# A graph layer with slice attention on one core: the preparation stage reordered, and the first tile's gathers moved ahead of the branch

**Profiler page.** One profiled execution on the slowest core, in us unless ns is written; L12 is line 12 of the kernel. 1 busy time (PEld: TensorE's weight loads), 2 busy tenths in 40 slices (PEclk: granted clock), 3 DMA queues, 4 the chain that ended last, 5 costly groups with the idle time before them and its releaser, 6 DMA issues. The chain is left out here.

```text
span 2521.5 us, 50237 instructions
## 1 busy us (share of the span) xinstructions
PE 2269.5 (90%) x13186; PEld 1955.2 (78%) x13186; DVE 1335.6 (53%) x3689; ACT 696.2 (28%) x2400; POOL 1683.5 (67%) x1797
## 2 busy tenths in 40 slices
PE   1368999998999999999999999999999999997999
PEld 0257888887878888888888878888888888884788
DVE  5635555555555555555555555555555555553222
ACT  5512222323323323232332333332222233221000
POOL 0067777777777777777777777777777777750730
PEclk9999999999999999999999999999999999997899
DMA  8843444444444444444444444444444444444982
GB/s 253 250 125 109 129 136 136 137 135 136 136 135 136 132 128 137 138 135 138 135 137 136 137 138 135 137 132 137 130 137 137 136 137 136 135 111 164 346 278 76
DMA packets 169181, 372.17 MB, mean 148 GB/s; under 512 B 38099, under 2 KB 86364, under 8 KB 168862
## 3 DMA queue, kind: packets, MB, share of 16 engines
q0 software_dynamic: 79968, 218.47, 30.7%
q1 hardware_dynamic: 74781, 137.09, 16.5%
q10 hardware_dynamic: 14112, 12.85, 1.5%
HBM read 304.04 MB, written 64.23 MB: 146 GB/s over the span
## 5 line engine op out<-in xcount | busy, mean ns | idle before, releaser
L1113 POOL DMA_INDIRECT a_rows<-table,a_idx x1666 | 1609.8, 966 | 511.3 <-issue 355.1
L1286 PE MATMUL ap_chunk<-a_spot,a_rows 128*128 128x96 f32 x6664 | 933.1, 279 | 138.0 <-DVE acc L1209 66.9
L1286 PEld LDWEIGHTS ap_chunk<-a_spot,a_rows 128*128 128x128 f32 x6664 | 880.6, 195 | 214.5 <-DVE acc L1209 84.1
L1209 DVE TENSOR_TENSOR acc<-acc,ap_chunk 128x192 f32 x1666 | 586.0, 352 | 772.9 <-PE ap_chunk L1286 706.3
L1301 PE MATMUL ap_acc<-w_sb,acc 128*128 128x257 f32 x3136 | 770.9, 389 | 0.0
L1301 PEld LDWEIGHTS ap_acc<-w_sb,acc 128*128 128x128 f32 x3136 | 575.7, 194 | 69.1
L785 ACT ACTIVATE s_ex<-s_lg,s_least 128x64 f32<-128x64 f32 x776 | 258.7, 334 | 155.7 <-DVE s_least L739 155.7
L776 ACT ACTIVATE s_hT<-sp_x 128x256 f32<-128x256 f32 x98 | 37.6, 383 | 711.4 <-PE sp_x L817 711.4
L1189 DVE TENSOR_TENSOR a_spot<-a_count,keys 128x384 f32<-128x384 f32 (+1 forms) x392 | 225.6, 576 | 1.0 <-issue 1.0
L848 PEld LDWEIGHTS sp_tok<-s_xn,s_sw 128*128 128x128 f32 x784 | 149.5, 191 | 64.2 <-issue 45.4
L848 PE MATMUL sp_tok<-s_xn,s_sw 128*128 128x256 f32 x784 | 186.7, 381 | 2.9 <-DVE s_sw L754 2.9
(11 more groups left out here) (161 smaller groups left out, 1234.9 us busy)
## 6 DMA issues: line engine op xcount, KB each, us to landing
mid<-s_sx SPq DMA_DIRECT2D x98, 384.0 KB, 3.1
o_sl<-mid SPq DMA_DIRECT2D x98, 384.0 KB, 5.9
a_rows<-table,a_idx POOLq DMA_INDIRECT x1666, 2.8
p_x<-in_x SPq DMA_DIRECT2D x14, 896.0 KB
table<-p_hn SPq DMA_DIRECT2D x14, 896.0 KB, 8.2
s_bs<-in_x SPq DMA_DIRECT2D x98, 128.0 KB
s_hrow<-table SPq DMA_DIRECT2D x98, 128.0 KB
out<-o_ot ACTq DMA_DIRECT2D x98, 128.0 KB, 3.9
```

The lines of the kernel that those rows point to most:

```text
L1113: pool.indirect_dma_start(out=rows[:, c, :], out_offset=None, in_=table, in_offset=bass.IndirectOffsetOnAxis(ap=idx[:, k, c:c + 1], axis=0 ...
L1209: nc.vector.tensor_tensor(a, a, p_chunk[:, c % BANKS, 0:KW].rearrange("p (a l) -> p a l", l=LOC), ALU.add).then_inc(added, 1)
L1286: e = nc.tensor.matmul(p_chunk[:, c % BANKS, h * KEYS:(h + 1) * KEYS], rows[:, c, h * P:(h + 1) * P], spot[:, c, :], start=True, stop=True)
```

**Old kernel.**

- time, median of 3 (lowest to highest): 2521.1 us (2519.36 to 2521.89)
- the profiled execution: own time, span: 2523.99 us, 2521.5 us
- busy share of the span: PE, DVE, ACT, POOL: 90%, 53%, 28%, 67%
- granted TensorE clock, mean: 0.982
- first gather issued, last gather issued: 138.8 us, 2254.8 us
- window 0 to 145 us: moved by DMA: 34.98 MB
- window 0 to 170 us: ACT `p_rows` waited for the lists' DMA: 24.2 us in 6 waits, longest 7.8 us
- same window: DVE `w_sb` waited for `p_w_last`: 6.0 us in 1 wait
- `p_w_last`, one load; `p_raw<-in_dst`, 14 loads: 1024.0 KB, median 11.6 us to landing; 119.0 KB each

**Task.**

```python
def gnn(h, weight, sl_w, sl_b, src, dst, edge_type):       # h: 12500 x 256, 212500 edges sorted by dst, 8 types
    hW = einsum('nd,rde->rne', h, weight)
    m = segment_sum(hW[edge_type, src], dst)
    deg = maximum(segment_sum(ones, dst), 1)[:, None]
    return h @ sl_w.T + sl_b + m / deg

x = x + gnn(layernorm(x), ...)
x = x + slice_attention(layernorm(x), ...)     # 8 heads, 64 slices; a token sum over all nodes, then a pass per node
```

**Modification.**

- Of the edge lists three are loaded instead of four: the shifted copy of `dst`, used to test the order, gives way to a comparison inside a row (127 pairs). The lists' landing buffer is doubled, and they are loaded two turns ahead.
- The ring of x tiles has four buffers instead of three, and SyncE issues each turn's store of the table ahead of the next loads.
- `mv`, `var`, `std`, `rstd` and `shift` have two buffers; VectorE makes `rstd` and `shift` right after `var`, and ScalarE takes the root ahead of the list conversion and copies the columns one turn later.
- The last weight row of each type was loaded spread over 128 partitions; now 8 rows are loaded to one partition, TensorE spreads them by a product with ones into PSUM, and VectorE subtracts from there in four pieces. The two loads of `w_sb` come one turn later.
- VectorE clears four of the 16 planes of the accumulator at the start, ScalarE six at the start and the rest later.
- In `main_pass` GpSimd issues the 17 gathers of the first tile before it reads the flag and branches.

```diff
-    XR = 3
+    XR = 4
-    raw = sb(scope, "p_raw", [MC, 4, 2, P], I32)
+    raw = sb(scope, "p_raw", [MC, 2, 3, 2, P], I32)
-    w_last = sb(scope, "p_w_last", [P, R, D])
+    w_last = sb(scope, "p_w_last", [1, R, D])
-    FOLD_AT = EDGE_TURNS + 1
+    FOLD_AT = EDGE_TURNS
+    CLEARED = 6
...
             def load_edges(e):
-                if e:
-                    sp.wait_ge(rows_ok, e)
-                for n, (a, shift) in enumerate(((dst, 0), (typ, 0), (src, 0), (dst, 1))):
-                    sp.dma_start(raw[:, n, :, :], edges(a, e, shift)).then_inc(raw_in, 16)
+                if e >= 2:
+                    sp.wait_ge(rows_ok, e - 1)
+                for n, a in enumerate((dst, typ, src)):
+                    sp.dma_start(raw[:, e % 2, n, :, :], edges(a, e)).then_inc(raw_in[e % 2], 16)
...
             for i in range(TURNS):
-                if i + 1 < EDGE_TURNS:
-                    load_edges(i + 1)
+                store_table(i)
                 if i + XR < TURNS:
                     load_x(i + XR)
-                store_table(i)
+                if i + 2 < EDGE_TURNS:
+                    load_edges(i + 2)
...
+                    sp.dma_start(w_last[:, :, :], w_rel[:, D - 1:D, :].rearrange("r a n -> a r n")).then_inc(last_in, 16)
...
-                if i in (4, 5):
-                    h = i - 4
+                if i in (5, 6):
+                    h = i - 5
                     sp.dma_start(w_sb[:, h, :, 0:D], ...).then_inc(rel_in, 16)
-                if i == 6:
-                    sp.dma_start(w_last[:, :, :], w_rel[:, D - 1:D, :].rearrange("r a n -> a r n").to_broadcast((P, R, D))).then_inc(rel_in, 16)
...
+            def last_rows(n):
+                dve.wait_ge(last_ps, n + 1)
+                ...
+                for h in range(DH):
+                    w = w_sb[:, h, n * R // 2:(n + 1) * R // 2, 0:D]
+                    nc.vector.tensor_tensor(w, w, p_fold[:, :, :].rearrange("p a (b d) -> p (a b) d", d=D), ALU.subtract).then_inc(rel_ok, 1)
...
+            for a in range(CLEARED, CLEARED + 4):
+                clear(a)
             for i in range(TURNS):
...
+                if i in (FOLD_AT, FOLD_AT + 1):
+                    last_rows(i - FOLD_AT)
...
+            for a in range(CLEARED):
+                clear(a)
             for i in range(TURNS):
+                deviation(i)
                 if i < EDGE_TURNS:
                     convert(i)
-                deviation(i)
                 centred(i)
-                if i < EDGE_TURNS:
-                    columns(i)
+                if 0 < i <= EDGE_TURNS:
+                    columns(i - 1)
...
+            for c in range(CPT):
+                pool.indirect_dma_start(
+                    out=rows[:, c, :], out_offset=None, in_=table,
+                    in_offset=bass.IndirectOffsetOnAxis(ap=idx[:, 0, c:c + 1], axis=0),
+                ).then_inc(gathered[c], 16)
             general = pool.value_load(flag[0:1, 0:1], min_val=0, max_val=1)
```

More of the change, by code:

```diff
@@ L150, in prepare @@
     stats = sb(scope, "p_stats", [P, TPT, 6])
[L151 to L155, removed]
+    mv = sb(scope, "p_mv", [P, 2, TPT, 2])
+    var = sb(scope, "p_var", [P, 2, TPT])
+    std = sb(scope, "p_std", [P, 2, TPT])
+    rstd = sb(scope, "p_rstd", [P, 2, TPT])
+    shift = sb(scope, "p_shift", [P, 2, TPT])
     slw = sb(scope, "p_slw", [P, DH, D])
     pick = sb(scope, "p_pick", [P, P])
-    raw = sb(scope, "p_raw", [MC, 4, 2, P], I32)
-    rows = sb(scope, "p_rows", [MC, 2, 4, 2, P])
+    raw = sb(scope, "p_raw", [MC, 2, 3, 2, P], I32)
+    rows = sb(scope, "p_rows", [MC, 2, 3, 2, P])
     key = sb(scope, "p_key", [MC, 2, 2, P])
     place = sb(scope, "p_place", [MC, 2, P])
-    junk = sb(scope, "p_junk", [MC, 2, P])
+    junk = sb(scope, "p_junk", [MC, 2, P - 1])
     ends = sb(scope, "p_ends", [MC, 3, TURNS])
@@ L201, in prepare @@
     table_out = [sem(f"table_out{b}") for b in range(2)]
-    raw_in = sem("raw_in")
+    raw_in = [sem(f"raw_in{b}") for b in range(2)]
     rows_ok = sem("rows_ok")
@@ L217, in prepare @@
     w_in = sem("w_in")
+    last_in = sem("last_in")
+    last_ps = sem("last_ps")
     tmp_ok = sem("tmp_ok")
@@ L229, in nodes, with edges @@
         return a[i * RING:(i + 1) * RING, :].rearrange("(p k) d -> p k d", k=TPT)
-    def edges(a, e, shift=0):
+    def edges(a, e):
         n = 2 * MC * P
-        return a[e * n + shift:(e + 1) * n + shift].rearrange("(e c p) -> c e p", e=2, p=P)
+        return a[e * n:(e + 1) * n].rearrange("(e c p) -> c e p", e=2, p=P)
     with nc.Block() as block:
@@ L257, in _ @@
             load_x(1)
+            load_edges(1)
             for h in range(DH):
@@ L260, in _ @@
             load_x(2)
+            load_x(3)
             for i in range(TURNS):
-                if i + 1 < EDGE_TURNS:
-                    load_edges(i + 1)
+                store_table(i)
                 if i + XR < TURNS:
                     load_x(i + XR)
-                store_table(i)
+                if i + 2 < EDGE_TURNS:
+                    load_edges(i + 2)
                 if i == 1:
@@ L278, in _ @@
                     sp.dma_start(tmp[:, :], temp.rearrange("a h b c -> (a b c) h").to_broadcast((P, H))).then_inc(w_in, 16)
-                if i in (4, 5):
-                    h = i - 4
+                if i in (5, 6):
+                    h = i - 5
                     sp.dma_start(w_sb[:, h, :, 0:D], w_rel[:, h * P:(h + 1) * P, :].rearrange("r p n -> p r n")).then_inc(rel_in, 16)
-                if i == 6:
-                    sp.dma_start(w_last[:, :, :], w_rel[:, D - 1:D, :].rearrange("r a n -> a r n").to_broadcast((P, R, D))).then_inc(rel_in, 16)
-                if i == FOLD_AT:
+                if i == EDGE_TURNS + 1:
                     sp.wait_ge(at_ok, 1)
                     sp.dma_start(starts.rearrange("(i c) -> c i", c=MC), at_i[:, :], allow_slow_non_contiguous=True).then_inc(starts_out, 16)
-                if i == FOLD_AT + 1:
+                if i == EDGE_TURNS + 2:
                     sp.wait_ge(starts_out, 16)
@@ L343, in edge_turn @@
                 nc.vector.tensor_tensor(place[:, :, :], rows[:, b, 0, :, :], start.to_broadcast((MC, 2, P)), ALU.subtract).then_inc(loc_ok, 1)
-                nc.vector.tensor_tensor(junk[:, :, :], rows[:, b, 0, :, :], rows[:, b, 3, :, :], ALU.subtract).then_inc(order_ok, 1)
+                nc.vector.tensor_tensor(junk[:, :, :], rows[:, b, 0, :, 0:P - 1], rows[:, b, 0, :, 1:P], ALU.subtract).then_inc(order_ok, 1)
                 nc.vector.tensor_copy(ends[:, 1, 2 * e:2 * e + 2], rows[:, b, 0, :, 0])
@@ L393, in fold, with clear @@
                     nc.vector.tensor_tensor(heads(wxs[:, h, :]), heads(p_small[:, :]), per_head(rtmp[:, :]), ALU.mult).then_inc(wx_ok, 1)
+            def clear(a):
+                nc.vector.memset(acc[:, a, 0:RING], 0.0).then_inc(acc_ok, 1)
+            def last_rows(n):
+                dve.wait_ge(last_ps, n + 1)
+                if n == 0:
+                    dve.wait_ge(rel_in, 16 * DH)
+                    dve.wait_ge(ones_col, 2)
+                for h in range(DH):
[3 more added lines that the diff above has]
+                clear(a)
             for i in range(TURNS):
+                b = i % 2
                 dve.wait_ge(x_in[i % XR], (i // XR + 1) * 16)
@@ L400, in _ @@
                 dve.wait_ge(stats_ok, i + 1)
+                if i >= 2:
+                    dve.wait_ge(shift_ok, i - 1)
+                    dve.wait_ge(std_ok, i - 1)
                 for k in range(TPT):
-                    e = nc.vector.bn_aggr(mv[:, k, :], stats[:, k, :])
+                    e = nc.vector.bn_aggr(mv[:, b, k, :], stats[:, k, :])
                 e.then_inc(mv_ok, 1)
                 dve.wait_ge(mv_ok, i + 1)
-                nc.vector.tensor_scalar(var[:, :], mv[:, :, 1], EPS, None, ALU.add).then_inc(var_ok, 1)
+                nc.vector.tensor_scalar(var[:, b, :], mv[:, b, :, 1], EPS, None, ALU.add).then_inc(var_ok, 1)
+                dve.wait_ge(std_ok, i + 1)
+                if i >= 2:
+                    dve.wait_ge(hn_ok, i - 1)
+                nc.vector.reciprocal(rstd[:, b, :], std[:, b, :]).then_inc(rstd_ok, 1)
+                dve.wait_ge(rstd_ok, i + 1)
+                nc.vector.scalar_tensor_tensor(out=shift[:, b, :], in0=mv[:, b, :, 0], scalar=-1.0, in1=rstd[:, b, :],
+                                               op0=ALU.mult, op1=ALU.mult).then_inc(shift_ok, 1)
+                if i < EDGE_TURNS:
+                    edge_turn(i)
                 if i == 1:
@@ L410, in _ @@
                     temperature()
[L411 to L424, removed]
-                if i < EDGE_TURNS:
-                    edge_turn(i)
-                if FOLD_AT <= i <= FOLD_AT + 2 * DH:
-                    fold(i - FOLD_AT)
+                if i in (FOLD_AT, FOLD_AT + 1):
+                    last_rows(i - FOLD_AT)
+                if FOLD_AT + 1 <= i <= FOLD_AT + 1 + 2 * DH:
+                    fold(i - FOLD_AT - 1)
```

(46 more changed lines are left out.)

**Predicted.** DMA transfers, with gaps where engines and queue wait in turn, were taken to bound the first 139 us. The preparation was to save 16 us and the moved gathers 0: 2521.1 - 16 = 2505 us, range 2496 to 2515 us.

**Effect.** Change in run time: +0.24%.

| | before | after |
|---|---|---|
| median of 18 runs (lowest to highest) | 2521.23 us (2517.80 to 2525.82) | 2528.75 us (2523.71 to 2532.54) |
| profiled execution: own time, span | 2523.99, 2521.5 us | 2527.26, 2524.8 us |
| mean granted TensorE clock | 0.982 | 0.965 |
| next stage's first instruction (GpSimd) | 134.05 us | 125.90 us |
| first gather, last gather issued | 138.78, 2254.78 us | 126.84, 2254.55 us |

The ratio of the times is 1.0024, 95% interval 1.0017 to 1.0031: slower by about 7.5 us, where 16 us less had been forecast. The table already says where to look. The gathers start 11.9 us earlier and end at the same time, and TensorE's last block begins 3.2 us later: from the first gather to that block it is 2207.7 us before and 2222.8 us after, 15.1 us more. (These two executions are 3.3 us apart, the medians 7.5 us.)

The account below looks back on a forecast made before the run.

Parts of the forecast that it names:

- The sum is 2521.1 - 16 = 2505: Whole kernel: 16 us less from the preparation, 0 from the moved gathers, giving 2505 us.
- The next stage begins near 118 us instead of 134.05: End of the preparation: fewer bytes and earlier loads let the main stage start 16 us sooner.
- The check by bytes: Preparation: about 31.2 MB left, 103 us at 304 GB/s, plus first load, last store and a small-packet stretch.
- The 304 GB/s: Preparation: DMA rate in the profile before, at 0.94 busy, used to turn the bytes left into 103 us.
- stays, about as long: Preparation: the wait for weights, 5.99 us on VectorE, moves from the spread row to `w_sb` at about equal length.
- the way to the other side: Preparation: VectorE stalls over 11 us behind `w_sb`, DMA idles, x is delayed; no front gain, about 2522 us.
- The 4.16 us of flag and branch are only moved behind the 17th gather: Start of the main stage: the 18th gather starts no sooner, so the moved gathers count 0 us.
- The two front terms: Preparation and start of the main stage: 16 us less from the preparation, 0 from the moved gathers.
- 0.03 for slower: Whole kernel: chance given to a time slower by over 0.2%, against 0.87 for faster by over 0.2%.

**Why the prediction was wrong.**

The kernel was forecast at 2505 us and took 2528.75 us, against 2521.23 us before. The parts that the change works on did get faster: the first gather starts 11.9 us earlier, three quarters of the 16 us forecast. A part that the diff doesn't touch, TensorE's long loop in the main stage, got slower by more.

**The main cause.** The change puts 17 machine instructions more into TensorE's stream ahead of the main loop. At each jump back of that loop TensorE had one idle time of over 1.5 us and a short one at most; now it has two, the second of 1.5 to 3.4 us, and the granted clock is at 0.5, the lower of the two levels (1.2 GHz), for 6.8 or 10.2 us there, where it was so for 3.4 us at most jumps before and at some not at all. Seventeen idle semaphore increments alone, in the kernel before, brought the same second wait and took the time from 2520.87 to 2539.52 us, 18.7 us more. The kernel after with the loop put back to its old place, all the rest of the change kept, took 2509.26 us, 19.5 us less than the kernel after; with the first gathers behind the branch as well it took 2511.10 us, 17.7 us less, though its first gather starts when that of the kernel after does. 2520.87 + 18.7 - 11.6 is the measured time within a microsecond, 11.6 us being what the change gains with the place kept (2520.87 - 2509.26). That it fits so closely is partly luck: each of the two terms is known to some 4 us.

That the waits are waits for code is a reading: the profile calls them "issue" or lays them on VectorE, which stands idle for 3.2 to 5.4 us of "issue" at the same jumps in all kernels. For the first wait of a jump it stays open how much of it is a wait for VectorE's `a_spot`. The second can't be one for VectorE: in the kernel before the same products start while VectorE is still idle. What is shown is that the second wait depends on the place of the loop in the stream and on nothing else that was varied. The Trainium skill, "Runtime: NRT & Kernel Launch", section "Instruction fetch mechanics", says that instructions come in blocks fetched in sequence and that a taken branch to a target outside the blocks held forces a fetch before execution goes on. The traces agree in kind (a wait at each jump, and a second one that came eight passes, with their weight loads 16 instructions, earlier when the code moved by 17); no run here measured the size of a block.

**"The sum is 2521.1 - 16 = 2505": the step that failed.** It took the rest of the kernel as fixed behind the barrier. The measured sum has a third term in the main stage, put at nothing without a reason: 15.1 us from the first gather to TensorE's last block in the two traces, 17.7 to 19.5 us by the medians of the kernels with the loop put back. The profile before had a hint of how little room there was: a lap, one turn of seven tiles with 119 gathers, takes 150 to 152 us at GpSimd's pace of 966 + 307 ns each (119 x 1.273 = 151.5 us), and TensorE is 90% busy. TensorE has 17 gathered buffers to fall behind by, which is why seven laps pass at the old pace. With some two microseconds more of wait and 2.6 us more of lost clock per lap (44.3 against 18.7 us, over ten laps) it then becomes the slower one: GpSimd, which never waited for a buffer before, stands 12.0 us more in laps 8 to 13, and most of these grow to 153 to 155 us.

**"The next stage begins near 118 us instead of 134.05": the right kind of gain, half its size.** It began at 125.90 us, 8.15 us earlier. The check by bytes had the bytes right: about 31.2 MB were forecast, and 31.24 MB were moved by 126 us. It had the rate wrong. The 304 GB/s were those of one window of 20 us; up to the next stage the mean was 247 GB/s before and 248 after. Up to 80 us the new order raised it (298 against 260 GB/s), then DMA's busy share fell to 0.51 and it was lost again. So the gain is about what the removed 1.9 MB take at the mean rate (1.9 MB at 247 GB/s, an estimate of 7.7 us), and by it the reordering added next to nothing. The forecast said that the wait for the weights "stays, about as long". It was 7.49 us for VectorE (5.99 before), but since VectorE held the next turn's statistics behind it, ScalarE stood idle for 10.97 us, and the stores and loads queued behind its rows stood too. The mechanism had been named as the way to the other side, with no gain at all; at 8.15 us half of the gain was there and half was missing. Of the other kernels with the new preparation, the one with 64 idle instructions more began the next stage at 126.6 us, and the two in which one product replaced eight began it at 122.2 and 123.3 us; whether that product is the reason was not tested.

**"The 4.16 us of flag and branch are only moved behind the 17th gather": wrong.** With the gathers first, the 18th followed the 17th after 0.30 us, the same gap as everywhere. GpSimd reaches the first gather 3.5 us sooner. With the gathers put back behind the branch the time was 2511.10 instead of 2509.26 us, too close to tell apart. The two front terms together, 138.78 to 126.84 us for the first gather, are 11.9 us. With the loop in its place, a first gather 14.6 us earlier than before ended the kernel 11.6 us earlier, and one 12.2 us earlier ended it 9.8 us earlier: most of the start reaches the end. In both, GpSimd never waited for TensorE, so it does, as forecast, set the pace when TensorE doesn't wait twice.

**The chances.** 0.03 for slower was far too little, since the forecast looked only at what the diff touches. The trace before already had TensorE's idle time of some 2.2 us at every jump and a clock that dipped there in some laps; the forecast had not looked at the loop's edge at all.

**What to carry to other kernels.**

In a kernel with a long loop body and a hardware loop, a change ahead of the loop shifts the loop in the instruction stream, and that can cost more than the change gives: 17 instructions cost 18.7 us here, more than the 11.6 us that the change gained. When a change in one stage makes another slower, compare the timelines of both traces at the loop's jump, and test with idle instructions put in ahead of the loop before the change itself is judged. Work that needs no decision can be issued ahead of a branch: the branch's 4 us then don't show on that engine, though what this is worth at the end was not resolved here.

**What the runs showed of the hardware that was not expected.**

- TensorE's short idle times at the jumps are dear through the clock. After 2.70 and 1.80 us of idle time with eight passes between, eight `ap_acc` passes (TensorE's products with the weights) took 3.79 us instead of 1.93 us, and the granted clock was 0.63 over 14 us. A single idle time can do as much to the next passes: with 64 idle instructions more, 3.69 us behind one of 2.38 us. But the low clock lasts longer where a second follows: 6.8 or 10.2 us at each of 20 jumps in the two kernels with a second wait; in the four without it, 3.4 us at 22 of 40 jumps, 6.8 us at 8 and not at all at 10.
- In the kernel after the granted clock was also low early in the main stage: 0.70 on average from 140 to 200 us, where the kernel before had 1.00. The early gathers alone don't bring it: the two other kernels that have them had 0.97 and 0.91 there.

```profile
140.00:200.00 60.00, 51.73 (x234) 43.81 (x234) 23.63 (x65) 3.39 (x7) 45.50 (x48) 0.70 0.36 104
```

  It cost nothing that can be seen, since GpSimd sets the pace there: GpSimd was busy 45.50 us in the window, against 45.42 us before.
- The mean length of a gather differs between executions, 965 to 978 ns in six profiles; with 1666 of them each nanosecond is 1.7 us, and the execution with 978 ns was 20 us longer than the median of its kernel.
